# The gate product of the dense feed-forward layer stays in PSUM until its tangent and (tanh + 1) x gate are made

### What does this kernel compute?

```python
# first layer; x is (2, 1024, 128), all weights float32
xn = _layernorm(x)
x = x + _L0_attn_ref(xn, ...) + _L0_ffn_ref(xn, w_gate, w_up, w_down)
# second layer: linear attention and 160 experts, of which each token uses 8
xn = _layernorm(x)
x = x + _L1_attn_ref(xn, ...) + _L1_ffn_ref(xn, ...)

def _L0_ffn_ref(x, w_gate, w_up, w_down):      # w_gate, w_up: (352, 128)
    def fp4_linear(x, w):
        xq = fp4_quant_dequant(x)              # blocks of 16 along the last dim
        wq = fp4_quant_dequant(w)
        return jnp.einsum('bsk,nk->bsn', xq, wq)
    gate = fp4_linear(x, w_gate)
    y = fp4_linear(x, w_up)
    h = jax.nn.silu(gate) * y                  # silu(g) = 0.5 * g * (1 + tanh(g / 2))
    return fp4_linear(h, w_down)
```

### What was edited?

VectorE no longer copies the gate product to SBUF. ScalarE reads it for the tangent in its PSUM bank, once it is filled. VectorE then waits for that tangent and makes (tanh + 1) x gate from PSUM into Gs; that instruction now drains the bank. In `hidden`, the multiplication in place and its wait fall away, and the last multiplication waits for the item to be drained. The tangent of tile t waits for the draining of tile t - 2, as TH has two buffers.

```diff
             def half_tanh(t):
-                act.wait_ge(S["drained"], filled_count(("g", t)))
-                nc.scalar.activation(TH[:, t % 2, :], Gs[:, t % 2, :], ACT.Tanh, scale=0.5).then_inc(S["th_act"], 1)
+                act.wait_ge(S["filled"], filled_count(("g", t)))
+                if t >= 2:
+                    act.wait_ge(S["drained"], filled_count(("g", t - 2)))
+                nc.scalar.activation(TH[:, t % 2, :], item_bank(("g", t))[:, 0:I0], ACT.Tanh, scale=0.5)\
+                    .then_inc(S["th_act"], 1)
...
             def hidden(t):
-                dve.wait_ge(S["th_act"], t + 1)
-                landed(STT(Gs[:, t % 2, :], TH[:, t % 2, :], 1.0, Gs[:, t % 2, :], ALU.add, ALU.mult))
                 if t >= HFRING:
                     dve.wait_ge(S["filled"], filled_count(("f", t - HFRING)))
+                dve.wait_ge(S["drained"], filled_count(("g", t)))
                 STT(HF[:, t % HFRING, :], Gs[:, t % 2, :], 0.5, filled(("u", t))[:, 0:I0], ALU.mult, ALU.mult)\
                     .then_inc(S["drained"], 1)
                 dve.drain()
...
                 elif kind == "g":
-                    src = filled(item)
-                    if n >= 2:
-                        dve.wait_ge(S["th_act"], n - 1)
-                    nc.vector.tensor_copy(Gs[:, n % 2, :], src[:, 0:I0]).then_inc(S["drained"], 1)
+                    src = filled(item)[:, 0:I0]
+                    dve.wait_ge(S["th_act"], n + 1)
+                    STT(Gs[:, n % 2, :], TH[:, n % 2, :], 1.0, src, ALU.add, ALU.mult).then_inc(S["drained"], 1)
```

### What does the profiler show before the change?

The page is one execution under the profiler, slowest core; times in us unless marked ns, Lnnn a source line. Parts: engine busy times, 40 slices in busy tenths (PEclk is TensorE's granted clock), DMA queues, the critical chain, the costliest instruction groups (busy, mean ns, idle before and its releaser), DMA issues.

```text
span 279.5 us, 4239 instructions; the slowest of 8 cores (274.9 to 279.5 us)
## 1 busy us (share of the span) xinstructions
PE 245.9 (88%) x1494; PEld 129.2 (46%) x1494; DVE 181.5 (65%) x436; ACT 170.7 (61%) x223; POOL 62.0 (22%) x60
## 2 busy tenths in 40 slices
PE   7568563887979989998889999999999899899995
PEld 3246211221222222352324486454555599787994
DVE  1534798586865677457577858862959776844543
ACT  7126850778984999968858846668777511234321
POOL 0063006000000000002000543133233350674530
PEclk9959975797995999999979999999999999999999
DMA  5700000000000000830006997524625464579000
GB/s 122 182 4 1 0 2 0 0 1 2 0 0 2 1 0 2 291 161 1 0 4 140 229 236 182 142 75 125 178 77 150 154 175 125 149 231 220 2 2 19
DMA packets 9018, 23.68 MB, mean 85 GB/s; under 512 B 1158, under 2 KB 3750, under 8 KB 8998
## 3 DMA queue, kind: packets, MB, share of 16 engines
q1 hardware_dynamic: 8710, 23.02, 30.3%
q10 hardware_dynamic: 288, 0.40, 0.7%
HBM read 23.12 MB, written 0.29 MB: 84 GB/s over the span
## 4 chain that ended last, share of the span: by engine, by line
PE 38%; issue 23%; DVE 12%; POOL 10%; ACT 9%; DMA 6%; SPq 0%; POOLq 0%; DVEq 0%; ACTq 0%
POOL HM L303 10%; PE PS L937 10%; ACT E L443 7%; PE PS L1105 5%; PE PS L1087 5%; PE PS L925 4%; DMA X<-x 3%; PE PS L906 3%; PE PS L1017 2%; DMA CB<-spread 2%; DVE K L622 1%; PE PS L909 1%; PE PS L958 1%; ACT OS L399 1%; PE PS L1038 1%
## 5 line engine op out<-in xcount | busy, mean ns | idle before, releaser
L443 ACT ACTIVATE E<-PS 128x1024 f32<-128x1024 f32 x128 | 122.7, 1042 | 31.1 <-PE PS L925 30.6
L937 PE MATMUL PS<-E,VS 128*32 128x512 f32 x512 | 73.1, 658 | 0.0
L303 POOL TENSOR_TENSOR HM<-PU,CB 128x512 f32<-128x512 f32 x37 | 48.0, 1304 | 91.0 <-DVE PU L765 68.6
L461 ACT ACTIVATE PT<-PS 128x512 f32<-128x512 f32 x40 | 23.9, 597 | 39.7 <-PE PS L1087 36.7
L765 DVE SCALAR_TENSOR_TENSOR PU<-PT,PS 128x512 f32<-128x512 f32 x40 | 27.3, 687 | 26.1 <-ACT PT L461 19.1
L1087 PE MATMUL PS<-XT,W 128*128 128x256 f32 x160 | 42.3, 387 | 0.7 <-ACT OS L399 0.7
L1105 PE MATMUL PS<-HM,W 128*128 128x256 f32 x160 | 41.3, 381 | 1.4 <-POOL HM L303 1.0
L925 PE MATMUL PS<-QKT 32*128 32x512 f16 x256 | 34.0, 403 | 8.6 <-ACT E L443 7.0
L1087 PEld LDWEIGHTS PS<-XT,W 128*128 128x128 f32 x160 | 28.6, 190 | 12.6 <-DVE PU L765 4.2
L1105 PEld LDWEIGHTS PS<-HM,W 128*128 128x128 f32 x160 | 30.1, 190 | 6.4 <-POOL HM L303 1.7
L925 PEld LDWEIGHTS PS<-QKT 32*128 32x128 f16 x256 | 8.4, 91 | 46.2 <-ACT E L443 32.0
(11 more groups left out here) (171 smaller groups left out, 275.7 us busy)
## 6 DMA issues: line engine op xcount, KB each, us to landing
W<-experts SPq DMA_DIRECT2D x20, 512.0 KB, 5.5
CB<-spread SPq DMA_DIRECT2D x40, 256.0 KB, 4.8
X<-x SPq DMA_DIRECT2D x2, 256.0 KB, 7.4
wL<-late SPq DMA_DIRECT2D x1, 432.0 KB, 7.8
wB<-bias SPq DMA_DIRECT2D x1, 208.0 KB, 9.3
wE<-early ACTq DMA_DIRECT2D x1, 194.0 KB, 4.3
wB<-bias ACTq DMA_DIRECT2D x1, 192.0 KB, 8.6
gu_raw<-w_gate SPq DMA_DIRECT2D x1, 176.0 KB
```

The source lines that it names most:

```text
L303: return ops.tensor_tensor(HM[:, n % HRING, :, :], PU[:, n % HRING, :, :], CB[:, c % CSLOTS, k:k + ITEM, :], ALU.mult)
L443: nc.scalar.activation(E[:, g % ERING, :, :], PS[:, b:b + 2, :], ACT.Exp, scale=SCALE0).then_inc(S["exp_act"], 1)
L461: nc.scalar.activation(PT[:, n % PRING, :, :], item_bank(("p", n)).rearrange("p (k n) -> p k n", k=ITEM), ACT.Tanh, scale=0.5).then_inc(S[ ...
L937: last = MM(PS[32 * c:32 * c + 32, VALUES_BANK, :], VS[:, k, HG * n + c, :], E[:, u // 2 % ERING, u % 2, :], start=(k == 0), stop=(k == NT ...
```

### How fast was the old version?

| what | value |
|---|---|
| time, median of 3 runs | 280.77 us (280.23 to 281.22) |
| profiled execution, its own time | 281.43 us |
| span of its slowest core (core 1) | 279.5 us |
| spans of its 8 cores | 274.9 to 279.5 us |
| TensorE matmul busy | 245.9 us (88%) |
| VectorE busy | 181.5 us (65%) |
| ScalarE busy | 170.7 us (61%) |
| GpSimd busy | 62.0 us (22%) |
| 78 to 90 us: TensorE, VectorE, ScalarE busy; granted clock | 9.48, 6.17, 7.29 us of 12.00; 0.72 |
| 165 to 184 us: the same | 18.98, 15.27, 10.66 us of 19.00; 1.00 |
| 184 to 205 us: the same | 21.00, 11.54, 16.43 us of 21.00; 1.00 |

### What was predicted before the run?

It took waits over one bank between TensorE and VectorE as the early bound, and TensorE, busy without a gap, from 165 us. Sum: 1.7 - 0.6 + 0.5 - 0.5 - 0.3 = +0.8 us, giving 281.6 us, range 280.0 to 283.4.

### What happened to the run time?

The edit cost 1.2% of the run time.

The changed kernel takes 283.44 us (median of 4 runs, 283.26 to 284.32); the kernel before took 280.50 us in the 4 runs beside it. The ratio is 1.0118 with a 95% interval of 1.0071 to 1.0166: slower by 1.2%. That is just outside the predicted range (280.0 to 283.4 us), on the side that was given the largest chance.

What follows compares the result with a forecast made beforehand.

Steps and rivals of the forecast that it cites:

- 1.4 us off again in three places: Time given back: 0.6 us from tile 2 on, 0.5 at later hidden multiplications, 0.3 for VectorE's freed time in the expert part.
- the part up to XT: First layer's start to the experts' input: 1.7 us later at tiles 0 and 1, less 0.6 given back; 1.1 us remain.
- the part behind XT: Tiles 4 and 5 and the expert part: 0.5 us added, 0.5 won back, 0.3 taken off; -0.3 us.
- From 79 to 90 us nothing is saturated, one bank passes between the engines: Where the change acts first: waits run gate product, copy, gate product, copy, over one bank between TensorE and VectorE.
- The hop over ScalarE costs 1.15 us at tile 0, 0.55 at tile 1, together 1.7: Bank freed later: tile 0 waits for the output copy and tangent, tile 1 for tangent and handoff; following transposes 1.7 us later.
- Nothing in the sum for the clock: The forecast sum held no term for TensorE's granted clock, at any place.
- 0.6 us given back, as the exponential behind tile 2's tangent no longer waits for a copy: Tangent starts at tile 2's filling, 0.55 us sooner after it; ScalarE sets the pace soon after 94 us; 0.6 us back.
- Tiles 4 and 5 lose 0.5 and win it back at the hidden multiplications: TensorE waits for one of two banks, 0.5 us more; later hidden multiplications drain 0.55 sooner; the two about cancel.
- The 0.3 us taken off for it: Expert part: VectorE's freed time was to shorten it by 0.3 us.
- The strongest way to the other side: Early delay absorbed, sooner tangents and 4 us less VectorE work shorten the part from 94 us: 279.6 us; faster 0.17.
- the ring of exponentials: Part of the way to the other side: ScalarE's exponentials absorb the early delay from tiles 0 and 1.
- The largest chance, 0.43: Whole kernel: chance given to slower by over 0.3%, against 0.40 within 0.3% and 0.17 faster.

### Why was the prediction right or wrong?

**The cause.** The kernel became 1.2% slower (280.5 to 283.4 us) mainly because the gate products of tiles 0 and 1 stand in the one PSUM bank that the items have there, and that bank is now freed behind ScalarE's tangent and not by a copy at once. The second product starts 2.55 us after the first instead of 1.45. It costs twice. As latency: with idle matmuls in TensorE's waits, which kept the clock at full speed on all cores, the stretch from ScalarE's attention output copy at 79 us to VectorE's copy of XT, the experts' input, at 130 us took 51.0 us with the change and 49.1 without. And through the clock: without them TensorE waited 1.71 us instead of 0.62, the granted clock fell to 1.2 GHz on every core, for some 7 to 10 us until 90 to 92 us, and the stretch took 54.5 us on average against 50.4, where the clock had fallen on five cores of eight. With the waits filled in both kernels the difference of the medians went from 2.9 to 1.5 us (279.8 against 278.3), that of the mean spans of the cores from 3.9 to 2.4: less than half of the loss is the clock. Behind XT another 0.57 us is lost at tiles 4 and 5, and 0.33 us near 226 us that is not explained.

**Two steps of the prediction failed.** It added 1.7 us at tiles 0 and 1 and 0.5 at tiles 4 and 5, and took 1.4 us off again in three places (0.6, 0.5 and 0.3). The added terms were near; of the 1.4 us nothing came back. And the clock had no term at all. From the slowest core before to the slowest after, the part up to XT was forecast at 1.1 us and grew by 2.59, of which 1.93 is latency and 0.66 clock; the part behind XT was forecast at -0.3 us and grew by 0.9. The slowest core of the profiled change happened to reach the output copy 0.57 us sooner.

**From 79 to 90 us nothing is saturated, one bank passes between the engines: right.** With the copy put back to free the bank at once, VectorE still waiting for the tangent, and idle matmuls holding the clock, 1.25 of the 1.93 us of latency up to XT went away. The other 0.68 are VectorE itself, which stands in line for ScalarE while the copy of the second weights (w_up) waits behind it. The time of that kernel (281.06 us) does not show the gain, as a second fall of the clock near 138 us made five of its cores 2.8 us longer than the other three.

**The hop over ScalarE costs 1.15 us at tile 0, 0.55 at tile 1, together 1.7: right at full clock.** With the clock held, the second gate product started 1.09 us later after the first (2.54 against 1.45), and the last multiplication of tile 0, which lies behind both gate tiles, came 1.65 us later (5.93 against 4.28 us after the output copy). ScalarE's queue was a little shorter than forecast, 0.49 us where 0.68 was allowed: so much the tangent gave when it was taken ahead of the output copy.

**Nothing in the sum for the clock: this step failed.** The sum priced the added waits alone, and every matmul after them as it had run before. In the changed kernel's slowest core the second gate product took 1.54 us instead of 0.86, the transposes of the second weights 0.85 instead of 0.53, and the streams after them ran at half clock too. The profile before showed the risk: a clock of 0.72 from 78 to 90 us on its slowest core, and a stretch of 51.8 us there against 49.1 on the cores that kept the clock. The change added idle time to TensorE in this place and moved every core to the slow side. In the comparison of slowest cores this is small (3.4 us of clock against 2.7), since the slowest core before had already paid; in the mean of the cores it is 3.5 against 1.3.

**0.6 us given back, as the exponential behind tile 2's tangent no longer waits for a copy: wrong, this step failed too.** The exponential does follow the filling of tile 2 sooner, 0.6 us (89.39 to 90.03) instead of 1.0 (87.31 to 88.31). But the next one then waits 0.77 us for TensorE, before 0.47: TensorE, not ScalarE, set the pace there. At full clock the stretch up to XT grew by 1.93 us, more than the 1.65 of its first part: nothing came back.

**Tiles 4 and 5 lose 0.5 and win it back at the hidden multiplications: half wrong.** The loss is 0.57 us. The up product waits 0.59 us for the bank of the gate product, and TensorE, which is busy without a gap there, keeps the delay to the end. The 0.5 us that the multiplications which drain sooner were to win back did not come. With the bank freed at once but VectorE waiting for the tangent, that wait was gone, but TensorE waited 0.53 us for a late exponential instead, and everything came 0.73 us late: there the order of VectorE's work costs as much as the bank. Nor did VectorE's 4 us of freed time shorten the expert part: from XT to the end the cores need 148.3 us instead of 147.4 where the clock falls once more near 140 us, and 146.7 where it does not, against 145.8 on the one core of the kernel before with idle matmuls that lacks the fall. The 0.3 us taken off for it was wrong in sign.

**The strongest way to the other side**, that the ring of exponentials would swallow the early delay, did not happen in any core: the stretch up to XT was 54.0 us or more on all eight. The largest chance, 0.43, was on slower, and that came true; that the time ended only just outside the range (283.44 against 283.4 us) is in part luck, as the clock's cost was already in the slowest core before.

### What carries over to other kernels?

A copy out of a PSUM bank looks like work that can be saved, but what counts is how long the bank is held: here 0.5 us of copy stood against a tangent, ScalarE's queue and a multiplication, in a part where one bank served all items. Before time is taken off a sum because some work starts or drains sooner, look at which engine is waited for next: of 1.4 us forecast to come back here, none did. Before pricing an added wait on TensorE, look at the granted clock of that stretch on every core; where some cores already run at half clock, price the matmuls after the wait at both levels. And when the slowest of several cores is the metric, compare like with like, since a change can move all cores to the level that only the slowest had before.

### What did the runs show of the hardware?

Eight idle matmuls of 128x128 in waits that were there anyway made the kernel before faster by 1.0% (278.3 us; ratio 0.9899, 0.9867 to 0.9932). In that kernel without them, all eight cores had the same waits of TensorE between 79 and 86 us (0.62, 0.29, 0.71 and 0.68 us), and yet the clock fell on five and not on three; the stretch behind took 49.1, 50.7 or 51.8 us.

From PSUM the tangent of 128x352 took 463 ns, from SBUF 497. The Trainium skill, page "Perfetto Trace Analysis", section "Optimizing Scalar/DVE Operations", gives ScalarE some 51 ns of overhead on PSUM and 93 on SBUF, a difference of 42; the 34 ns measured here agree in sign and roughly in size. The same section gives VectorE about 60 ns on SBUF and 125 on PSUM. Here the trace differs: the same multiplication took 518 ns with both inputs in SBUF and 520 ns with one in PSUM, and the measurement decides.
